# Graph-convolution kernel on one core: matmuls of zeros before the last messages, x and its bias moved into the prologue, indices four groups at a time, DVE's last messages and the branches reordered

## The chip, the cores and the metric

The kernel runs on one core of a Trainium2 chip. The metric is the device time of that core in microseconds (us), from start to end of one execution. The time before the change is 689.49 us, the median of three runs (688.67 to 693.09).

## The reference, cut to what matters

There are 3125 nodes with 256 features and 53125 edges, sorted by their target node `dst`. All is float32.

```
h1  = x @ aw_W + aw_b
C   = 0.5 * (cos(edge_weight * pi / 10) + 1)
Wf  = ssp(ssp(edge_attr @ m1_W + m1_b) @ m2_W + m2_b) * C      # ssp(v) = softplus(v) - log 2
agg = segment_sum(h1[src] * Wf, dst)
out = layernorm(x + ssp(agg @ o1_W + o1_b) @ o2_W + o2_b)
```

## The kernel before, in words

The edges are padded to 104 groups of 512 (`NG`, four tiles of 128 each), the nodes to 25 tiles of 128. There are three stages.

**Prologue.** SyncE (SP) issues all loads on one DMA queue (from L248). PE computes h1 in 13 units of two tiles (`h1(u)`, L512), DVE adds the bias of each (L772), and SP stores each unit to the DRAM tensor `h1_table` (L275). DVE has a small table `between` (L767) of other work to do between those units: the square of the cosine, and `clamp1(0)` and `act1(0)` of group 0. After the last unit PE writes four matmuls of zeros into PSUM (L642, semaphore `banks_open`), which lets ACT lay the bias of m2 there (`lay_bias`, L389). Then each of PE, ACT and DVE loads `widest_span`, a number read from the data, and branches: `If(widest_span < WIN): edges(True)`, `Else: edges(False)` (L449, L656, L920). `edges(False)` is a slow form for graphs whose edges spread widely; this data takes `edges(True)`, which stands first, so that the code of `edges(False)` has to be jumped over at its end.

**Edge loop.** In a step s of `edges` PE does `m2(s)` (16 matmuls, L542), `m1(s+2)` (8, L528), `sum_tiles(s-2)` (L557: sums messages of equal targets, each tile into 32 rows) and `place_tiles(s-3)` (L570: puts these rows at their place in a window of 64 nodes). ACT does the exp and ln of both softplus (L383, L370, L396, L375), copies the tile sums out (`copy_tiles`, L404) and lays the bias (L389). DVE does the clamps (`clamp2` L781, `clamp1` L754), the max with the linear part (`filt` L790, `act1` L762), the two selection matrices (`match_own` L814, `weigh_own` L826; `place_own` L821), `message` (L798: the filter times the gathered rows) and `add_own` (L808: the window's sum added to `agg`, at a start that `value_load` reads into a register, L863). POOL (GpSimd) gathers the rows of h1: `gather` (L334) is four indirect DMAs to a group, into one of four buffers `msg`. Their indices are copied for each group from `src_sb` to `idx_now` (`copy_indices`, L321). SP reloads the attributes every second group (L280). After group 8 or so SP issues the load of all of x into z (L287, 3200 KB), then the two output weights (L288, L289).

**The end of the edges and the output stage.** `last_messages` on DVE handles the last group in halves: four `value_load` first, then selection, clamps, `filt` and `message` (L888 on). PE's last `sum_tiles(103)` waits for these messages, then come `place_tiles` and the last `add_own`. When the gathers are done, POOL adds `o2_bias` to z, tile by tile (L351, semaphore `xb_ready`). The output stage runs over 7 chunks: `o1` on PE (L668), softplus on ACT and DVE (L461, L938, L470, L946), `o2` (L680), the sum with z (L956), the statistics (L961, L964), the norm (L483) and the store (L300).

Of the kernel before, what the change touches and what calls it, by code (L numbers as in the profile page):

```python
# [31 lines left out]
I32 = mybir.dt.int32  # L32
# [23 lines left out]
def gnn_resnorm_kernel(nc, x, xT, attrT, src, dst, dst_groups, edge_weight,  # L56
# [16 lines left out]
    with ExitStack() as ctx:  # L73
# [63 lines left out]
        idx_now = sb("idx_now", [P, 4, TILES], I32)  # L137
# [26 lines left out]
        x_loaded = sem("x_loaded")  # L164
# [82 lines left out]
        def _(sp):  # L247
# [22 lines left out]
            sp.dma_start(m2_sb[:, :, :], m2_W.rearrange("(k p) f -> p k f", p=P)).then_inc(m2_loaded, 16)  # L270

# [15 lines left out]
            sp.dma_start(z[:, :, :], x.rearrange("(t p) f -> p t f", p=P)).then_inc(x_loaded, 16)  # L287
# [20 lines left out]
        @block.gpsimd  # L308
        def _(pool):
            pool.memset(ident[:, :], 0.0).then_inc(consts_ready, 1)  # L310
            pool.wait_ge(consts_ready, 1)
            pool.affine_select(out=ident[:, :], in_=ident[:, :], compare_op=ALU.not_equal, fill=1.0, base=0,
                               pattern=[[-1, P]], channel_multiplier=1).then_inc(consts_ready, 1)
            pool.iota(iota_i[:, :], [[1, WIN]], base=0, channel_multiplier=0).then_inc(consts_ready, 1)
            pool.iota(part_i[:, :], [[0, 1]], base=0, channel_multiplier=1).then_inc(consts_ready, 1)
            nc.gpsimd.memset(agg[:, :, :], 0.0).then_inc(slow_added, 1)
            pool.wait_ge(edge_loaded, 48)

            def copy_indices(g, k):

                pool.tensor_copy(idx_now[:, k, :], src_sb[:, bass.ds(g * TILES, TILES)]).then_inc(idx_ready, 1)  # L321

            def gather(g, k, q, last=False):

                if positive(g - 3):
                    pool.wait_ge(msg_read, g - 3)
                if not last and positive(q + k // 3):

                    pool.wait_ge(gathered[(k + 1) % 4], q * (16 * TILES) + k // 3 * 16 * TILES)
                pool.wait_ge(idx_ready, g + 1)  # L330
                if not last:
                    copy_indices(g + 1, (k + 1) % 4)
                for j in range(TILES):
                    pool.indirect_dma_start(msg[:, k, j * F:(j + 1) * F], None, h1_table,  # L334
                                            bass.IndirectOffsetOnAxis(idx_now[:, k, j:j + 1], 0))\
                        .then_inc(gathered[k], 16)

            copy_indices(0, 0)
            pool.wait_ge(h1_stored, 16 * UNITS)
            for k in range(4):  # L340
                gather(k, k, 0)
            with pool.Fori(1, NG // UNROLL - 1) as q:
                for k in range(4):
                    gather(q * UNROLL + k, k, q)
            for k in range(4):
                gather(NG - UNROLL + k, k, NG // UNROLL - 1, last=(k == 3))

            pool.wait_ge(x_loaded, 16)
            pool.wait_ge(bias_loaded, 64)
            for t in range(NTILES):  # L350
                last = pool.tensor_tensor(z[:, t, :], z[:, t, :], o2_bias[:, :], ALU.add)  # L351
            last.then_inc(xb_ready, 1)

        @block.scalar
        def _(act):
# [93 lines left out]
            with act.If(widest_span < WIN):  # L449
                edges(True)  # L450
            with act.Else():
                edges(False)
# [47 lines left out]
        def _(pe):  # L500
# [47 lines left out]
            def sum_tiles(g, k, messages, u1_busy, tail):  # L548

                pe.wait_ge(msg_ready, messages)  # L550
# [105 lines left out]
            with pe.If(widest_span < WIN):  # L656
                edges(True)
            with pe.Else():
                edges(False)
# [33 lines left out]
        def _(dve):  # L693
# [73 lines left out]
            between = {6: square_cosine, H1_BEFORE_M1 + 1: lambda: clamp1(0, 0), H1_BEFORE_M1 + 2: lambda: act1(0, 0)}  # L767
            dve.wait_ge(bias_loaded, 64)
            for u in range(UNITS):
# [5 lines left out]
                if u in between:  # L775
                    between[u]()

# [106 lines left out]
            def last_messages(fits):  # L884

                g, k = NG - 1, (NG - 1) % UNROLL
                left = range(g - 3 if fits else g - 1, g + 1)
                start = [dve.value_load(base_i[0:1, n:n + 1], min_val=0, max_val=N) for n in left] if fits else []  # L888
                if fits:
                    match_own(g, k)  # L890
                    place_own(g, k)
                    weigh_own(g, k)
                    add_own(left[0], win_sum[left[0] % 2], start[0])
                for half in range(2):
                    clamp2(g, k, half)
                for half in range(2):
                    filt(g, k, half)
                    message(g, k, g // UNROLL, half)
                for i, n in enumerate(left):
                    if not fits:  # L900
                        add_all(n, n % UNROLL)
                    elif i > 0:
                        add_own(n, win_sum[n % 2], start[i])
# [16 lines left out]
            with dve.If(widest_span < WIN):  # L920
                edges(True)
            with dve.Else():
                edges(False)
# [56 lines left out]
            for c in range(CHUNKS + 2):  # L980
# [6 lines left out]
                if c == 1:  # L987
                    dve.wait_ge(xb_ready, 1)
# [52 lines left out]
```

## Time and profile before

| what | value |
|---|---|
| median of three runs | 689.49 us |
| the profiled execution | 689.88 us |
| its span, first to last instruction | 688.1 us (1.8 us lie around it) |
| PE busy | 651.3 us, 95% |
| DVE busy | 623.8 us, 91% |
| ACT busy | 594.6 us, 86% |
| POOL busy | 489.7 us, 71% |
| mean granted clock of TensorE | 0.98 |

Times of rows are microseconds from the start of the span. "Busy" is the share of time in which the engine had an instruction in work, so a busy engine may still be waiting inside of it. The granted clock is TensorE's: 1.00 is 2.4 GHz, 0.50 is 1.2 GHz.

### The profile page before, as it was taken

The page shows a single profiled execution, that of the slowest core. Times are in us where ns is not written, and L with a number is a line of the kernel's source. Part 1 is how long each engine was busy: PE and PEld are TensorE (multiplying, and loading weights), DVE is VectorE, ACT ScalarE, POOL GpSimd, SP SyncE. Part 2 cuts the span into 40 slices and gives each one's busy share as a digit, 9 for nine tenths or more (in the row PEclk, how much of TensorE's full clock was granted, in tenths as well). Part 3 has the DMA queues.
Part 4 walks back from the last instruction along what each step waited for, and adds up shares of the span by engine and source line. Part 5 has one row for each costly group of instructions (what it writes and reads, how often), then busy time and mean ns, then how long its engine had stood idle before and what let it go on. Part 6 is the DMA issues. An engine that isn't in the chain of part 4 may idle for free.

```text
span 688.1 us, 16158 instructions
## 1 busy us (share of the span) xinstructions
PE 651.3 (95%) x5264; PEld 490.0 (71%) x5264; DVE 623.8 (91%) x1095; ACT 594.6 (86%) x691; POOL 489.7 (71%) x554
## 2 busy tenths in 40 slices
PE   6989988999999999999999999999999999976992
PEld 5867766777777777777777777777777777753671
DVE  4569978999999999999999999999999999992785
ACT  2179978999999999999999999999999999961574
POOL 3068888878788878787888787878887878888000
PEclk9999998999999999999999999999999999996998
DMA  8643375434434343343434343443434343320022
GB/s 265 224 125 111 121 249 185 130 111 125 122 111 125 113 123 114 123 121 115 126 110 128 108 129 110 125 124 111 126 111 125 111 125 119 103 77 3 24 68 96
DMA packets 40759, 83.82 MB, mean 122 GB/s; under 512 B 8228, under 2 KB 19647, under 8 KB 40743
## 3 DMA queue, kind: packets, MB, share of 16 engines
q0 software_dynamic: 19968, 54.55, 26.0%
q1 hardware_dynamic: 20775, 29.07, 13.7%
q8 instruction: 8, 0.13, 0.1%
q14 instruction: 8, 0.07, 0.0%
HBM read 77.11 MB, written 6.48 MB: 121 GB/s over the span
## 4 chain that ended last, share of the span: by engine, by line
PE 87%; DVE 5%; ACT 3%; DMA 2%; issue 2%; DVEq 1%; POOL 0%; ACTq 0%; SPq 0%; POOLq 0%
PE psum L542 52%; PE psum L528 16%; PE psum L557 8%; PE psum L570 3%; PE psum L668 3%; PE psum L512 3%; PE psum L680 2%; DMA msg<-h_table,idx_now 1%; DMA xT_sb<-in_xT 1%; ACT e L375 1%; DVE msg L798 1%; DVE e L790 1%; DVE e L781 1%; DVE a L946 0%; DVE stats L961 0%
## 5 line engine op out<-in xcount | busy, mean ns | idle before, releaser
L334 POOL DMA_INDIRECT msg<-h_table,idx_now x416 | 441.7, 1062 | 112.2 <-issue 108.7
L542 PE MATMUL psum<-m_sb,a 128*128 128x256 f32 x1664 | 388.2, 386 | 1.4 <-ACT psum L389 1.2
L542 PEld LDWEIGHTS psum<-m_sb,a 128*128 128x128 f32 x1664 | 308.5, 190 | 50.3 <-issue 2.6
L798 DVE TENSOR_TENSOR msg<-e,msg 128x1024 f32<-128x1024 f32 (+1 forms) x105 | 127.4, 1214 | 5.3 <-DMA msg<-h_table,idx_now 5.0
L396 ACT ACTIVATE e<-e,half_one 128x1024 f32<-128x1024 f32 (+1 forms) x105 | 119.4, 1137 | 9.3 <-DVE e L781 9.2
L762 DVE SCALAR_TENSOR_TENSOR a<-psum,e 128x1024 f32<-128x1024 f32 x104 | 126.1, 1213 | 1.3 <-ACT e L375 1.2
L790 DVE SCALAR_TENSOR_TENSOR e<-psum,e 128x1024 f32<-128x1024 f32 (+1 forms) x105 | 126.7, 1206 | 0.6 <-ACT e L396 0.5
L375 ACT ACTIVATE e<-e,half_one 128x1024 f32<-128x1024 f32 x104 | 118.1, 1136 | 5.6 <-DVE e L754 5.6
L528 PE MATMUL psum<-att,m_sb 64*128 64x256 f32 x832 | 118.6, 404 | 4.0 <-ACT tiles_sb L404 4.0
L389 ACT ACTIVATE psum<-m_bias 128x1024 f32<-128x1024 f32 x104 | 106.8, 1028 | 14.5 <-PE psum L642 3.5
L370 ACT ACTIVATE e<-psum 128x1024 f32<-128x1024 f32 x104 | 106.5, 1024 | 14.1 <-PE psum L528 11.9
L383 ACT ACTIVATE e<-psum 128x1024 f32<-128x1024 f32 (+1 forms) x105 | 106.2, 1012 | 3.1 <-PE psum L542 2.9
L528 PEld LDWEIGHTS psum<-att,m_sb 64*128 64x128 f32 x832 | 72.5, 187 | 42.8 <-issue 37.6
L754 DVE TENSOR_SCALAR e<-e 128x1024 f32<-128x1024 f32 x104 | 72.3, 695 | 9.3 <-ACT e L370 4.2
L557 PE MATMUL psum<-msg,own_sel 128*32 128x256 f32 x832 | 67.3, 396 | 7.6 <-DVE msg L798 6.9
L781 DVE TENSOR_SCALAR e<-e 128x1024 f32<-128x1024 f32 (+1 forms) x105 | 72.2, 688 | 1.6 <-ACT e L383 1.6
L570 PEld LDWEIGHTS psum<-place,tiles_sb 128*32 128x32 f32 x1664 | 39.2, 112 | 18.6 <-issue 1.0
L557 PEld LDWEIGHTS psum<-msg,own_sel 128*32 128x32 f32 x832 | 16.5, 108 | 42.1 <-issue 32.9
L321 POOL COPY idx_now<-src_sb 128x4 int32 (+1 forms) x104 | 22.0, 212 | 30.8 <-DMA h_table<-h_sb 28.9
L570 PE MATMUL psum<-place,tiles_sb 128*32 128x64 f32 x1664 | 43.0, 222 | 0.1
L404 ACT ACTIVATE tiles_sb<-psum 128x256 f32<-128x256 f32 x104 | 38.4, 369 | 3.8 <-PE psum L557 3.8
L512 PE MATMUL psum<-aw_sb,xT_sb 128*128 128x256 f32 x100 | 25.5, 418 | 6.6 <-DMA xT_sb<-in_xT 6.2
(71 smaller groups left out, 336.9 us busy)
## 6 DMA issues: line engine op xcount, KB each, us to landing
att<-in_attrT SPq DMA_DIRECT2D x52, 256.0 KB, 2.8
msg<-h_table,idx_now POOLq DMA_INDIRECT x416
z<-in_x SPq DMA_DIRECT2D x1, 3200.0 KB, 16.0
h_table<-h_sb SPq DMA_DIRECT2D x12, 256.0 KB, 3.0
out<-z SPq DMA_DIRECT2D x5, 512.0 KB
xT_sb<-in_xT SPq DMA_DIRECT2D x1, 1152.0 KB, 10.0
xT_sb<-in_xT SPq DMA_DIRECT2D x2, 512.0 KB, 6.6
xT_sb<-in_xT SPq DMA_DIRECT2D x1, 1024.0 KB, 8.0
```

The lines of the kernel that those rows point to most:

```text
L334: pool.indirect_dma_start(msg[:, k, j * F:(j + 1) * F], None, h1_table, bass.IndirectOffsetOnAxis(idx_now[:, k, j:j + 1], 0))\
L370: nc.scalar.activation(e1[:, b, :], u1[b], ACT.Exp).then_inc(exp1_done, 1)
L375: nc.scalar.activation(e1[:, b, :], e1[:, b, :], ACT.Ln, bias=half_one[:, 0:1], scale=0.5)\
L383: nc.scalar.activation(part(e2[:, b, :], half), u2_part(b, half), ACT.Exp).then_inc(exp2_done, 1)
L389: nc.scalar.activation(u2[k % 2].rearrange("p a (t f) -> p (a t) f", f=F), m2_bias[:, :].unsqueeze(1).to_broadcast([P, TILES, F]), ACT.Copy)\
L396: nc.scalar.activation(part(e2[:, b, :], half), part(e2[:, b, :], half), ACT.Ln, bias=half_one[:, 0:1], scale=0.5).then_inc(ln2_done, 1)
L528: last = nc.tensor.matmul(u1[b][:, eh, h * HE:(h + 1) * HE], m1_sb[rows, h * P:(h + 1) * P], att[rows, k // 2, k % 2 * HE:(k % 2 + 1) * HE ...
L542: last = nc.tensor.matmul(u2[b][:, h, j * F:(j + 1) * F], a1[:, b, e0:e0 + P], m2_sb[:, kf, :], start=False, stop=(kf == KF - 1), skip_gro ...
L557: last = nc.tensor.matmul(tile_sum[(k + 1) % 2][j * TWIN:(j + 1) * TWIN, :], own_sel[:, k, j, :], msg[:, k, j * F:(j + 1) * F], start=True ...
L762: nc.vector.scalar_tensor_tensor(out=a1[:, b, :].rearrange("p (h e) -> p h e", h=KF), in0=u1[b], scalar=-LN2, in1=e1[:, b, :].rearrange("p ...
L790: nc.vector.scalar_tensor_tensor(out=e, in0=u2_part(b, half), scalar=-LN2, in1=e, op0=ALU.add, op1=ALU.max).then_inc(wf_ready, 1)
L798: nc.vector.tensor_tensor(rows, part(e2[:, k % 2, :], half), rows, ALU.mult).then_inc(msg_ready, 1)
```

## The change

- SP loads x in three pieces (8, 4 and 13 tiles) in the prologue, ahead of the stores of h1; the load after group 8 is gone. DVE, not POOL, adds `o2_bias` to z, in three instructions (`residual`), after units 8 and 9 of h1 and after the last unit.
- POOL copies the indices of four groups at once, so the loop is unrolled over eight groups. The wait for `h1_stored` stands ahead of each gather.
- Ahead of the last `sum_tiles(103)` PE executes 12 matmuls of zeros (128x128 by 128x512, bfloat16), as soon as `wf_ready` says that group 102 is through `filt`. They go to the PSUM bank of an even group, and nothing reads them.
- `last_messages` on DVE: the clamps of the two halves come first, the four `value_load` are spread between other instructions, and `filt` and `message` follow half by half.
- On PE, ACT and DVE the branches are turned round: `edges(False)` stands first and is jumped over at the start, `edges(True)` stands last.

```
--- before.py
+++ after.py
@@ -134,7 +134,7 @@
         a1 = sb("a1", [P, 2, KF * GE])
         e2 = sb("e2", [P, 2, TILES * F])
         msg = sb("msg", [P, 4, TILES * F])
-        idx_now = sb("idx_now", [P, 4, TILES], I32)
+        idx_now = sb("idx_now", [P, 2, UNROLL * TILES], I32)
         sel = sb("sel", [P, 2, TILES, WIN])
         agg = sb("agg", [P, KF, NP + WIN])
 
@@ -161,7 +161,8 @@
         o_loaded = sem("o_loaded")
         XT_CUTS = [0, 512, 1024, 2048, NP]
         xT_loaded = [sem(f"xT_loaded{i}") for i in range(4)]
-        x_loaded = sem("x_loaded")
+        X_CUTS = [0, 8, 12, NTILES]
+        x_loaded = [sem(f"x_loaded{i}") for i in range(3)]
         att_loaded = [sem(f"att_loaded{i}") for i in range(2)]
 
         consts_ready = sem("consts_ready")
@@ -268,6 +269,10 @@
             for c in range(2):
                 sp.dma_start(att[:, c, :], attrT[:, c * 2 * HE:(c + 1) * 2 * HE]).then_inc(att_loaded[c], 16)
             sp.dma_start(m2_sb[:, :, :], m2_W.rearrange("(k p) f -> p k f", p=P)).then_inc(m2_loaded, 16)
+            x_v = x.rearrange("(t p) f -> p t f", p=P)
+            for i in range(3):
+                a, b = X_CUTS[i], X_CUTS[i + 1]
+                sp.dma_start(z[:, a:b, :], x_v[:, a:b, :]).then_inc(x_loaded[i], 16)
 
             for u in range(UNITS):
                 n = min(2, NTILES - 2 * u)
@@ -284,7 +289,6 @@
                 for k in range(2):
                     attributes(q, k)
 
-            sp.dma_start(z[:, :, :], x.rearrange("(t p) f -> p t f", p=P)).then_inc(x_loaded, 16)
             sp.dma_start(o1_sb[:, :, :], o1_W.rearrange("(k p) f -> p k f", p=P)).then_inc(o_loaded, 16)
             sp.dma_start(o2_sb[:, :, :], o2_W.rearrange("(k p) f -> p k f", p=P)).then_inc(o_loaded, 16)
             with sp.Fori(4, NG // UNROLL) as q:
@@ -316,40 +320,41 @@
             nc.gpsimd.memset(agg[:, :, :], 0.0).then_inc(slow_added, 1)
             pool.wait_ge(edge_loaded, 48)
 
-            def copy_indices(g, k):
-
-                pool.tensor_copy(idx_now[:, k, :], src_sb[:, bass.ds(g * TILES, TILES)]).then_inc(idx_ready, 1)
-
-            def gather(g, k, q, last=False):
-
-                if positive(g - 3):
-                    pool.wait_ge(msg_read, g - 3)
-                if not last and positive(q + k // 3):
-
-                    pool.wait_ge(gathered[(k + 1) % 4], q * (16 * TILES) + k // 3 * 16 * TILES)
-                pool.wait_ge(idx_ready, g + 1)
-                if not last:
-                    copy_indices(g + 1, (k + 1) % 4)
+            BLOCK = UNROLL * TILES
+
+            def copy_indices(n, c):
+
+                pool.tensor_copy(idx_now[:, c, :], src_sb[:, bass.ds(n * BLOCK, BLOCK)]).then_inc(idx_ready, 1)
+
+            def gather(g, k, n, last=False):
+
+                if k % UNROLL == 0:
+                    pool.wait_ge(idx_ready, n + 1)
+                if k % UNROLL == 2 and not last:
+                    for i in range(UNROLL):
+                        if positive(n):
+                            pool.wait_ge(gathered[i], n * (16 * TILES))
+                    copy_indices(n + 1, 1 - k // UNROLL)
+                read = g - 3 if isinstance(g, int) else nc.snap(g - 3)
+                pool.wait_ge(h1_stored, 16 * UNITS)
+                if positive(read):
+                    pool.wait_ge(msg_read, read)
                 for j in range(TILES):
-                    pool.indirect_dma_start(msg[:, k, j * F:(j + 1) * F], None, h1_table,
-                                            bass.IndirectOffsetOnAxis(idx_now[:, k, j:j + 1], 0))\
-                        .then_inc(gathered[k], 16)
-
+                    i = k % UNROLL * TILES + j
+                    pool.indirect_dma_start(msg[:, k % UNROLL, j * F:(j + 1) * F], None, h1_table,
+                                            bass.IndirectOffsetOnAxis(idx_now[:, k // UNROLL, i:i + 1], 0))\
+                        .then_inc(gathered[k % UNROLL], 16)
+
+            turn = 2 * UNROLL
+            assert NG % turn == 0
             copy_indices(0, 0)
-            pool.wait_ge(h1_stored, 16 * UNITS)
-            for k in range(4):
-                gather(k, k, 0)
-            with pool.Fori(1, NG // UNROLL - 1) as q:
-                for k in range(4):
-                    gather(q * UNROLL + k, k, q)
-            for k in range(4):
-                gather(NG - UNROLL + k, k, NG // UNROLL - 1, last=(k == 3))
-
-            pool.wait_ge(x_loaded, 16)
-            pool.wait_ge(bias_loaded, 64)
-            for t in range(NTILES):
-                last = pool.tensor_tensor(z[:, t, :], z[:, t, :], o2_bias[:, :], ALU.add)
-            last.then_inc(xb_ready, 1)
+            for k in range(turn):
+                gather(k, k, k // UNROLL)
+            with pool.Fori(1, NG // turn - 1) as q:
+                for k in range(turn):
+                    gather(q * turn + k, k, q * 2 + k // UNROLL)
+            for k in range(turn):
+                gather(NG - turn + k, k, NG // UNROLL - 2 + k // UNROLL, last=(k >= UNROLL))
 
         @block.scalar
         def _(act):
@@ -446,10 +451,10 @@
                     copy_tiles(NG - 2, NG - 2)
                     copy_tiles(NG - 1, NG - 1)
 
-            with act.If(widest_span < WIN):
+            with act.If(widest_span > WIN - 1):
+                edges(False)
+            with act.Else():
                 edges(True)
-            with act.Else():
-                edges(False)
 
 
             def o_exp(c):
@@ -547,6 +552,11 @@
 
             def sum_tiles(g, k, messages, u1_busy, tail):
 
+                if tail and g == NG - 1:
+                    pe.wait_ge(wf_ready, NG - 1)
+                    for _ in range(12):
+                        nc.tensor.matmul(u2[NG % 2][:, 0, :], zeros_bf[:, 0:P], zeros_bf[:, :], start=True, stop=True,
+                                         skip_group_check=True)
                 pe.wait_ge(msg_ready, messages)
                 if tail:
                     pe.wait_ge(tiles_copied, g - 1)
@@ -653,10 +663,10 @@
                 for s in range(NG - UNROLL, NG + 3 if fits else NG + 2):
                     step(s, s % UNROLL, fits, s // UNROLL)
 
-            with pe.If(widest_span < WIN):
+            with pe.If(widest_span > WIN - 1):
+                edges(False)
+            with pe.Else():
                 edges(True)
-            with pe.Else():
-                edges(False)
 
 
             def o1(c):
@@ -764,7 +774,16 @@
                                                op0=ALU.add, op1=ALU.max).then_inc(a1_ready, 1)
 
 
-            between = {6: square_cosine, H1_BEFORE_M1 + 1: lambda: clamp1(0, 0), H1_BEFORE_M1 + 2: lambda: act1(0, 0)}
+            def residual(i):
+
+                a, b = X_CUTS[i], X_CUTS[i + 1]
+                dve.wait_ge(x_loaded[i], 16)
+                nc.vector.tensor_tensor(z[:, a:b, :], z[:, a:b, :],
+                                        o2_bias[:, :].unsqueeze(1).to_broadcast([P, b - a, F]), ALU.add)\
+                  .then_inc(xb_ready, 1)
+
+            between = {6: square_cosine, H1_BEFORE_M1: lambda: residual(0),
+                       H1_BEFORE_M1 + 1: lambda: (clamp1(0, 0), residual(1)), H1_BEFORE_M1 + 2: lambda: act1(0, 0)}
             dve.wait_ge(bias_loaded, 64)
             for u in range(UNITS):
                 n = min(2, NTILES - 2 * u)
@@ -774,6 +793,7 @@
                                         aw_bias[:, :].unsqueeze(1).to_broadcast([P, n, F]), ALU.add).then_inc(h1_ready, 1)
                 if u in between:
                     between[u]()
+            residual(2)
 
             def clamp2(g, k, half=None):
                 dve.wait_ge(exp2_done, count(g, half))
@@ -884,23 +904,31 @@
             def last_messages(fits):
 
                 g, k = NG - 1, (NG - 1) % UNROLL
-                left = range(g - 3 if fits else g - 1, g + 1)
-                start = [dve.value_load(base_i[0:1, n:n + 1], min_val=0, max_val=N) for n in left] if fits else []
+
+                def window_start(n):
+                    return dve.value_load(base_i[0:1, n:n + 1], min_val=0, max_val=N) if fits else None
+
                 if fits:
                     match_own(g, k)
+                clamp2(g, k, 0)
+                first = window_start(g - 3)
+                clamp2(g, k, 1)
+                if fits:
                     place_own(g, k)
                     weigh_own(g, k)
-                    add_own(left[0], win_sum[left[0] % 2], start[0])
-                for half in range(2):
-                    clamp2(g, k, half)
-                for half in range(2):
-                    filt(g, k, half)
-                    message(g, k, g // UNROLL, half)
-                for i, n in enumerate(left):
-                    if not fits:
+                    add_own(g - 3, win_sum[(g - 3) % 2], first)
+                filt(g, k, 0)
+                starts = [window_start(g - 2)]
+                message(g, k, g // UNROLL, 0)
+                starts.append(window_start(g - 1))
+                filt(g, k, 1)
+                starts.append(window_start(g))
+                message(g, k, g // UNROLL, 1)
+                for i, n in enumerate((g - 2, g - 1, g)):
+                    if fits:
+                        add_own(n, win_sum[n % 2], starts[i])
+                    elif i > 0:
                         add_all(n, n % UNROLL)
-                    elif i > 0:
-                        add_own(n, win_sum[n % 2], start[i])
 
             dve.wait_ge(cut_ready, 1)
             dve.wait_ge(windows_ready, 1)
@@ -917,10 +945,10 @@
                     step(s, s % UNROLL, fits, s // UNROLL)
                 last_messages(fits)
 
-            with dve.If(widest_span < WIN):
+            with dve.If(widest_span > WIN - 1):
+                edges(False)
+            with dve.Else():
                 edges(True)
-            with dve.Else():
-                edges(False)
 
 
             steps = [0]
@@ -985,7 +1013,7 @@
                 if c < CHUNKS:
                     o_act(c)
                 if c == 1:
-                    dve.wait_ge(xb_ready, 1)
+                    dve.wait_ge(xb_ready, 3)
                 if 1 <= c <= CHUNKS:
                     o_sum(c - 1)
```

## Rows read from the trace of the kernel before

**Rows 1.** Windows, stretch: busy us (instructions) of each engine, PEclk, DMA share, GB/s

```profile
100.00:120.00 20.00, 16.25 (x111) 11.64 (x109) 17.47 (x28) 15.12 (x17) 16.39 (x18) 0.83 0.68 216
...
200.00:300.00 100.00, 100.00 (x870) 75.89 (x869) 99.04 (x164) 97.46 (x111) 80.39 (x91) 1.00 0.39 119
...
625.00:630.00 5.00, 1.97 (x6) 1.17 (x4) 0.29 (x1) 0.00 (x0) 5.00 (x8) 0.50 0.04 10
```

**Rows 2.** Chain that ended last, m2(101): start, us, what

```profile
600.05 3.65 PE psum L542 x16
```

**Rows 3.** Timeline, m2(2) and m2(47): start, us, engine, line

```profile
47.60 3.72 PE L542 MATMUL psum<-m_sb,a 128*128 128x256 f32 x16
...
302.58 3.72 PE L542 MATMUL psum<-m_sb,a 128*128 128x256 f32 x16
```

**Rows 4.** Timeline, the load of x and what waited, with idle before and releaser

```profile
91.75 0.44 SPq L287 DMA_DIRECT2D z<-in_x  x1
...
92.23 7.38 SPq L288 DMA_DIRECT2D o_sb<-in_o_W  x1
...
100.58 1.23 DVE L798 TENSOR_TENSOR msg<-e,msg 128x1024 f32<-128x1024 f32 x1 [4.01 <-DMA msg<-h_table,idx_now]
...
105.04 2.08 PE L528 MATMUL psum<-att,m_sb 64*128 64x256 f32 x8 [3.75 <-ACT tiles_sb L404]
```

**Rows 5.** Timelines of POOL, DVE and PE, before the load of x

```profile
69.43 1.88 POOL L334 DMA_INDIRECT msg<-h_table,idx_now  x1 [0.30 <-issue]
...
74.44 1.22 DVE L798 TENSOR_TENSOR msg<-e,msg 128x1024 f32<-128x1024 f32 x1 [0.53 <-DMA msg<-h_table,idx_now]
...
80.80 3.69 PE L542 MATMUL psum<-m_sb,a 128*128 128x256 f32 x16
...
92.07 3.72 PE L542 MATMUL psum<-m_sb,a 128*128 128x256 f32 x16
```

**Rows 6.** Timeline of the prologue's end

```profile
29.08 0.69 DVE L772 TENSOR_TENSOR h_sb<-psum,aw_bias 128x512 f32<-128x512 f32 x1 [3.16 <-PE psum L512]
...
34.45 1.09 DVE L772 TENSOR_TENSOR h_sb<-psum,aw_bias 128x512 f32<-128x512 f32 x2
...
35.69 1.02 PE L642 MATMUL psum<-zeros_bf 128*128 128x512 bf16 x4 [0.61 <-DVE h_sb L772]
...
37.72 0.19 POOL L321 COPY idx_now<-src_sb 128x4 int32<-128x4 int32 x1 [28.95 <-DMA h_table<-h_sb]
...
39.70 0.69 DVE L754 TENSOR_SCALAR e<-e 128x1024 f32<-128x1024 f32 x1 [4.15 <-ACT e L370]
```

**Rows 7.** Windows of the prologue, columns as in rows 1

```profile
12.00:24.00 12.00, 11.61 (x60) 10.05 (x59) 7.28 (x17) 2.65 (x3) 0.00 (x0) 1.00 1.04 384
24.00:36.00 12.00, 11.39 (x60) 9.15 (x59) 6.37 (x11) 2.17 (x2) 0.00 (x0) 1.00 0.37 123
```

**Rows 8.** Page, DMA issues: count, KB each, us to landing

```profile
z<-in_x SPq DMA_DIRECT2D x1, 3200.0 KB, 16.0
```

**Rows 9.** Timeline of the last messages and the start of the output stage

```profile
613.87 19.62 POOL L351 TENSOR_TENSOR z<-z,o_bias 128x256 f32<-128x256 f32 x25
...
616.18 0.32 DVE L814 TENSOR_TENSOR own_sel<-iota,rel 128x128 f32<-128x128 f32 x1 [1.11 <-PE psum L557]
...
621.58 1.11 DVE L798 TENSOR_TENSOR msg<-e,msg 128x512 f32<-128x512 f32 x1
...
622.74 1.08 PE L557 MATMUL psum<-msg,own_sel 128*32 128x256 f32 x8 [6.75 <-DVE msg L798]
...
625.18 0.29 DVE L808 TENSOR_TENSOR agg<-agg,psum 128x128 f32 x1 [0.48 <-PE psum L570]
...
628.06 8.92 PE L668 MATMUL psum<-agg,o_sb 128*128 128x384 f32 x16 [3.03 <-issue]
```

**Rows 10.** Chain, the first o1 (8 of 128x384) and the third (8 of 128x512)

```profile
628.06 5.47 PE psum L668 x8
...
640.32 3.43 PE psum L668 x8
```

## The prediction

> **What bounds the kernel now.** I read the windows first, then the chain that ended last, then the timelines of the stretches that differ from the rest. Through the loop PE is busy all the time at the full granted clock, with DVE at 99% and ACT at 97% right behind [rows 1]. The chain runs through PE alone there [rows 2], and the 54 groups from m2(47) to m2(101) give (600.05 - 302.58) / 54 = 5.509 us each [rows 2, 3]. Nothing in this change makes that group shorter, so what it can win lies where the loop is disturbed and around it.
>
> There are three such places. (a) From m2(2) to m2(101) 552.45 us pass, 99 groups at 5.509 are 545.4, so 7.05 us are lost inside the loop [rows 2, 3]. They fall where x is loaded: a message waits 4.01 us for its gather, PE waits 3.75 us after it and then works at 1.2 GHz for a while, so that the mean clock of that stretch is 0.83 [rows 1, 4]. (b) After the loop PE idles 6.75 us until the last message is there [rows 9], its clock is down to 0.50 [rows 1], and the last add to agg ends at 625.47. (c) PE then does nothing until 628.06, although o1 needed only that add; the profile gives this as "issue", 3.03 us since the last matmul [rows 9]. The first o1 takes 5.47 us for 8 matmuls of 384 columns, the third 3.43 us for 8 of 512 [rows 10]; by columns 384 at full clock are 2.6 us.
>
> **The change, part by part.** The sum is made against the profiled execution (689.88 us, 0.39 above the median of the three runs, which is 0.06%).
>
> Load of x and its bias, prologue side. DVE gets 8 + 4 tiles = 3072 elements per partition before the last unit of h1. A two-input instruction of 1024 elements takes 1.22 us [rows 5], and back to back the start of the next comes 1.13 later, so the two cost 3.3 us. From 29.08 to the end at 35.54 DVE has some 1.5 us of idle time between the units of h1 (after the 3.16 that end with unit 8), so h1_ready(13) comes 1.7 us later, and with it banks_open, ACT's bias, and the gathers, which waited for the last store of h1 until 37.72 [rows 6]. The third residual (3328 elements, 3.5 us) lies in the 4.15 us in which DVE waits for exp1(1) [rows 6]; if that cover were gone it would cost up to 3.5. SP passes three loads (3.3 MB) ahead of the stores of h1. From 12 to 24 us the DMA engines are full at 384 GB/s, from 24 to 36 they are 37% busy [rows 7]. x at that rate needs 8.5 us, and (1 - 0.37) * 12 = 7.6 us are free before 36; with the 1.7 us of delay it fits just about. Were x as slow as in the loop (16.0 us to land, [rows 8]), the stores would end 7.5 us late; PE's own later start of 3.1 covers a part, 3 to 5 would show. And SP stood 7.38 us at the issue behind the load of x [rows 4]; here the stores of h1 stand there, and they have until 36. I take nothing beyond the 1.7; bounds 0 to 5.
>
> Branches, start. All three engines now jump over the slow form at the start. The price is that of the jump at the end, at most PE's 3.03 us of idleness [rows 9]. ACT and PE reach it while the bias is laid; about 1.0 us of bias hides part of it, then exp1(1), clamp, ln, act1(1) and m2(1) follow one another without slack. DVE's jump lies under the third residual. I take +1.4 (bounds 0, if the target is at hand, and 3).
>
> Branches, end. The gap goes: o1 starts when agg is done, 628.06 - 625.5 = 2.55 us sooner [rows 9] (bounds 0 and 2.55). The Trainium skill (Runtime: NRT & Kernel Launch, "Instruction fetch mechanics") says that code is prefetched in sequence only, and that a taken branch out of the window has to fetch first. By that rule both the gap at the end and the price at the start are real; without it (the gap as plain issue time) both terms would be zero and the sum 1.15 us higher.
>
> Load of x, loop side. The 7.05 us of (a) go, but for 0.15 of the first groups: -6.9 (bounds -7.05, and +9 by the first rival). The output weights (512 KB) are still loaded there: 1.4 us of DMA at 384 GB/s, which is inside the gathers' lead.
>
> Indices. Per group one copy of 0.19 us [rows 6] leaves POOL three times in four; waits come in. POOL is not on the chain, so 0.
>
> Last messages. Before, DVE's message(102) ended at 615.07, then it stood 1.11 us in value_load until 616.18 [rows 9]; 25 adds of POOL ran beside it and everything up to the end of message(103) at 622.69 took 7.6 us. Now: message(102) 614.9; match 615.15; first half clamp (half of 0.69) 615.5, second 615.85; place, weigh, add_own 616.6; filt 617.2; message 617.9; filt 618.5; message 619.2, each half at about 0.6; the loads hide behind these, 0.15 more for what doesn't: 619.3. Then sum_tiles 0.6, the copy 0.4, place_tiles 0.4, add 0.3 at full clock plus handovers: agg ends at 621.2 instead of 625.47. That is -4.3 (bounds -5 and -2.5, if each value_load shows).
>
> Zero matmuls. They start at about 616. Four of this shape took 1.02 us [rows 6], so twelve take at most 3.1 and end at 619.1, before the last messages are there; they delay nothing. They leave less than 1 us of PE's 6.75 idle us. Both times that the clock is low in these rows PE had stood still before, 3.75 and 6.75 us [rows 1, 4, 9]. So o1 of chunk 0 takes 2.6 instead of 5.47: -2.85 (bounds -2.85 and 0; below nothing, the matmuls could delay the sum by 0.5). The sums at full clock are in the -4.3.
>
> Sum: +1.7 +1.4 -6.9 -4.3 -2.55 -2.85 = -13.5; 689.88 - 13.5 = **676.4 us**.
>
> **Rivals.** (1) *The gathers become the bound* (slower than before). Before x was loaded, POOL was not ahead. One of its gather instructions takes 1.88 instead of 0.95 us where it runs beside DVE's two clamps, and then the message waits 0.53 us for its data [rows 5]. From m2 at 80.80 to m2 at 92.07, two groups, are 11.27 us [rows 5], 5.635 each, where 5.509 is PE's own. The stall by the load of x gave POOL a lead that then held to the end. Without the stall that pattern may last: 0.126 to 0.16 us in each of 95 groups, +12 to +15 on 676.4, that is 688.4 to 691.6; I take 0.15, 690.7, above the 689.88 of before. The new prologue speaks against it: PE starts 3.1 us later, POOL only 1.7, so POOL has 1.4 us more lead, and a copy less. It decides from a POOL group longer than 5.509 on average; to be slower than before it needs 0.142 us more than that, all through. The Trainium skill (SBUF — State Buffer, "SBUF: two separate sides") calls the port that DVE and GpSimd share an exclusive lock, and says that descriptors of GpSimd's DMAs can't be written while DVE holds it. The 1.88 us agree.
>
> (2) *The clock falls all the same*, for zeros may not count as work. Nothing in these rows shows what zeros do. Then the sums take 0.9 and o1 2.85 more: 676.4 + 3.7 = 680.1.
>
> (3) *The prologue is short of DMA*: x holds up the stores, the first gathers come late: +3, 679.4. For it speaks the full DMA up to 24 us, against it the 37% after [rows 7].
>
> (4) *The gap before o1 stays*, since it isn't the jump: then the price at the start is missing too, 676.4 + 2.55 - 1.4 = 677.6.
>
> **How the numbers follow.** Forecast 0.62, rival 1 0.13 (half of it above 689.88), rival 2 0.07, rival 3 0.12, rival 4 0.06. The forecast's own terms give 673.5 (no price of the jump, DVE's tail at its best) to 679. The range 673 to 684 takes in rivals 2 to 4 and a rival 1 that ends after half of the loop; the 690 of its full form, about 0.1, and combined misses are left out. About 1% (7 us) is what a measurement of this kernel can tell from no change: faster by over 1% is all below 682.6, 0.87; within 1% rival 1 in full, 0.10; slower 0.03, if not every second group but nearly each has such a long gather, 0.93 us more at a time.
>
> **What would show it.** The window 100 to 120 at clock 1.00, no wait of a message for a gather, m2(101) - m2(2) at 545.5 us (rival 1: 555 and more, with many waits of L798 for the DMA). m2(2) at 50.7 instead of 47.60; PE and ACT with gaps of issue at 38 to 42. The zeros end before the last L557; L557 starts 3.4 us sooner after the last m2, clock 1.00 to the end, the first o1 at 2.6 us and within 0.1 us of the last add. The forecast is wrong above 682 by the loop, and below 673 if the prologue costs nothing at all.

## The result, and the profile after

The changed kernel takes 687.5 us (median of 13 runs), the kernel before 689.96 us (13 runs beside them); the ratio is 0.9947, 95% interval 0.9926 to 0.9968. That is 0.5% faster where 2.0% was forecast, outside the range of 673 to 684. The ratio leaves out one run of the changed kernel that took 698.85 us, of which there is no trace; its other twelve took 686.5 to 688.3 us. The profiled executions have spans of 686.3 and 688.1 us.

The loop is as clean as forecast. The window in which x was loaded before now has a busy PE and clock 1.00 (windows of the changed kernel, columns as in [rows 1]). The end of the prologue, where the clock was 1.00 before, now has a low one, and the tail has it as before:

```profile
38.00:40.00 2.00, 0.00 (x0) 0.00 (x0) 1.95 (x1) 2.00 (x3) 0.00 (x0) 0.50 0.72 220
...
100.00:120.00 20.00, 20.00 (x183) 15.16 (x182) 19.84 (x35) 19.56 (x23) 15.57 (x17) 1.00 0.47 145
...
625.00:630.00 5.00, 4.31 (x41) 2.56 (x34) 0.58 (x2) 0.38 (x1) 0.00 (x0) 0.50 0.00 0
```

Timeline of PE at the start of the changed kernel (matmuls of zeros, m2(0) in two pieces, m2(1), m2(2)):

```profile
36.56 1.30 PE L652 MATMUL psum<-zeros_bf 128*128 128x512 bf16 x4 [2.02 <-DVE h_sb L791]
42.27 1.62 PE L547 MATMUL psum<-m_sb,a 128*128 128x256 f32 x3 [4.41 <-issue]
45.31 5.68 PE L547 MATMUL psum<-m_sb,a 128*128 128x256 f32 x13 [1.41 <-issue]
...
51.98 3.72 PE L547 MATMUL psum<-m_sb,a 128*128 128x256 f32 x16
...
56.70 3.50 PE L547 MATMUL psum<-m_sb,a 128*128 128x256 f32 x15
```

m2(2) starts at 56.70 instead of 47.60 [rows 3]. PE stands 4.41 and again 1.41 us without waiting for anything the profile shows (before, the first of these places had a wait of 1.21 us for ACT's bias, and the second none). m2(0) is at clock 0.50 but for its end: its 16 matmuls take 7.3 us, where m2(1) takes 3.7.

Timeline of the tail of the changed kernel (m2(103), the last gather, zeros, the last messages, first o1):

```profile
612.77 3.72 PE L547 MATMUL psum<-m_sb,a 128*128 128x256 f32 x16
...
618.08 2.76 PE L558 MATMUL psum<-zeros_bf 128*128 128x512 bf16 x12
...
618.36 0.95 POOL L344 DMA_INDIRECT msg<-h_table,idx_now  x1 [0.30 <-issue]
...
621.92 0.69 DVE L818 TENSOR_TENSOR msg<-e,msg 128x512 f32<-128x512 f32 x1 [2.44 <-DMA msg<-h_table,idx_now]
...
624.11 0.98 PE L567 MATMUL psum<-msg,own_sel 128*32 128x256 f32 x8 [3.26 <-DVE msg L818]
...
626.43 0.29 DVE L828 TENSOR_TENSOR agg<-agg,psum 128x128 f32 x1 [0.47 <-PE psum L580]
...
626.86 8.35 PE L678 MATMUL psum<-agg,o_sb 128*128 128x384 f32 x16 [0.59 <-DVE agg L828]
```

And of the kernel before, m2(103), which the rows ahead do not have:

```profile
610.44 1.78 PE L542 MATMUL psum<-m_sb,a 128*128 128x256 f32 x7
```

DVE is ready for the first half of the last messages at 619.48, as meant, but the last gather instruction has only ended at 619.31 and its data lands 2.6 us later. So PE stands 3.26 us after the zeros, and the clock falls once more, in the window 624 to 625. The chain gives the first o1 4.93 us:

```profile
626.73 0.14 issue
626.86 4.93 PE psum L678 x8
```

Stretch by stretch, after less before:

| stretch | before | after | difference | forecast |
|---|---|---|---|---|
| start to m2(2) | 47.60 | 56.70 | +9.10 | +3.1 |
| m2(2) to m2(103) | 562.84 | 556.07 | -6.77 | -6.9 |
| m2(103) to the end of the last add | 15.03 | 13.95 | -1.08 | -4.3 |
| last add to the first o1 | 2.59 | 0.14 | -2.45 | -2.55 |
| first o1 | 5.47 | 4.93 | -0.54 | -2.85 |
| the rest of the span | 54.57 | 54.51 | -0.06 | 0 |
| span | 688.1 | 686.3 | -1.8 | -13.5 |

The first stretch also holds how early the loads at the very start landed, which differs from one profile to the next: DVE's bias of unit 8 of h1 starts at 29.08 before and at 28.54 here, and between 27.88 and 29.29 over all profiles of this document. Counted from that instruction, m2(2) comes 18.52 us later before and 28.16 us later here, which is +9.64.

### The profile page after: what moved, and what is told of

It is laid out like the page before. It is cut to its first block, busy times and chain, and to the rows that moved or that the text cites. A ratio compares the mean times of both kernels' runs of the same rounds, so it can differ in the third digit from the quotient of the medians.

```text
span 686.3 us, 15991 instructions
## 1 busy us (share of the span) xinstructions
PE 653.2 (95%) x5276; PEld 491.2 (72%) x5276; DVE 628.9 (92%) x1098; ACT 594.4 (87%) x691; POOL 461.3 (67%) x451
## 4 chain that ended last, share of the span: by engine, by line
POOL 48%; issue 24%; DMA 11%; PE 10%; DVE 3%; ACT 1%; SPq 1%; POOLq 1%; DVEq 0%; ACTq 0%
POOL msg L344 48%; DMA msg<-h_table,idx_now 10%; PE psum L678 3%; PE psum L547 2%; PE psum L690 2%; PE psum L517 2%; DMA xT_sb<-in_xT 1%; PE psum L533 1%; POOL idx_now L327 1%; DVE a L974 1%; DVE z L781 0%; DVE stats L989 0%; ACT z L488 0%; DVE h_sb L791 0%; ACT e L466 0%
## 5 line engine op out<-in xcount | busy, mean ns | idle before, releaser
L344 POOL DMA_INDIRECT msg<-h_table,idx_now x416 | 449.6, 1081 | 156.2 <-issue 115.9
L533 PEld LDWEIGHTS psum<-att,m_sb 64*128 64x128 f32 x832 | 71.8, 186 | 39.0 <-issue 34.1
L801 DVE TENSOR_SCALAR e<-e 128x1024 f32<-128x1024 f32 (+1 forms) x105 | 71.8, 685 | 8.1 <-ACT e L388 8.1
L828 DVE TENSOR_TENSOR agg<-agg,psum 128x128 f32 x104 | 29.2, 281 | 1.9 <-PE psum L580 1.9
```

The source lines that it names most:

```text
L344: pool.indirect_dma_start(msg[:, k % UNROLL, j * F:(j + 1) * F], None, h1_table, bass.IndirectOffsetOnAxis(idx_now[:, k // UNROLL, i:i + 1 ...
L533: last = nc.tensor.matmul(u1[b][:, eh, h * HE:(h + 1) * HE], m1_sb[rows, h * P:(h + 1) * P], att[rows, k // 2, k % 2 * HE:(k % 2 + 1) * HE ...
```

## The experiments

"Loop" is m2(2) to m2(103). All times are medians; the kernel before took 689.7 to 690.0 beside these. A name that begins with a_ is the changed kernel with one thing altered, with b_ the kernel before, d_ and f_ build on both.

**a_pe_back.** PE's `If` alone is turned back:

```
-            with pe.If(widest_span > WIN - 1):
-                edges(False)
-            with pe.Else():
-                edges(True)
+            with pe.If(widest_span < WIN):
+                edges(True)
+            with pe.Else():
+                edges(False)
```

> The changed kernel with PE's branch alone as before (fits form first). Theory 1, PE's jump at the start is what costs (two stretches of issue, 4.41 and 1.41 us, and the low clock that goes with them): m2(2) starts near 50.5 instead of 56.70, the gap before the first o1 comes back (+2.5), the sum is 3 to 4 us faster than the changed kernel, 684. Theory 2, the low clock comes from the residuals on DVE that let PE stand before the matmuls of zeros: m2(2) stays above 54 and the sum is 0 to 1 us slower than the changed kernel, 688.

698.64 us, ratio to before 1.012 (1.009 to 1.015): 11 us slower than the changed kernel. The first half of theory 1 holds, m2(2) starts at 50.70, 6.0 us sooner (5.75 counted from unit 8). But the loop takes 568.39 us, 12.3 more, which neither theory expected. The waits of this kernel name it (who waited for whom, us in total, times, longest):

```profile
DVE msg L818 <- DMA msg<-h_table,idx_now: 25.2, 49, 2.5
```

In the changed kernel it is one wait, of 2.4 us. A stretch of its timeline shows the pattern of [rows 5], now all through the loop:

```profile
309.29 1.95 POOL L344 DMA_INDIRECT msg<-h_table,idx_now  x1 [0.30 <-PE psum L567]
...
309.53 0.68 DVE L801 TENSOR_SCALAR e<-e 128x1024 f32<-128x1024 f32 x1
310.13 0.28 DVE L834 TENSOR_TENSOR own_sel<-iota,rel 128x128 f32<-128x128 f32 x1
310.34 0.68 DVE L764 TENSOR_SCALAR e<-e 128x1024 f32<-128x1024 f32 x1
...
314.32 1.22 DVE L818 TENSOR_TENSOR msg<-e,msg 128x1024 f32<-128x1024 f32 x1 [0.48 <-DMA msg<-h_table,idx_now]
```

The gather instruction, 0.95 us by itself, runs into both clamps and ends 0.22 us after the second; five instructions later the message waits 0.48. 48 of the 416 gather instructions take more than 1.7 us here, from 56 to 613 us; in the changed kernel it is six, all before 95 us.

**b_x.** The kernel before, with the three loads of x and `residual` as in the diff and the old load and adds of POOL gone.

> The kernel before with x and its bias in the prologue alone. Theory 1: m2(2) at 49.5 to 51 instead of 47.60, m2(2) to m2(101) 545.5 instead of 552.45, total 4 to 5 us faster than before, 685. Theory 2: clock down at 37 us, m2(2) at 54, total about the same as before, 690. The rival of the prediction, gathers as the bound: m2(2) to m2(101) at 555 or more, total 692 or more.

696.57 us, ratio 1.008 (1.005 to 1.011). m2(2) at 50.47, the loop 569.29, 49 messages wait, 23.4 us: the rival of the prediction. By itself the move of x makes this kernel 6 to 7 us slower. DVE's bias of unit 8 and PE at the start:

```profile
27.99 0.69 DVE L780 TENSOR_TENSOR h_sb<-psum,aw_bias 128x512 f32<-128x512 f32 x1 [3.16 <-PE psum L511]
...
36.23 0.81 PE L641 MATMUL psum<-zeros_bf 128*128 128x512 bf16 x3 [2.24 <-DVE h_sb L780]
38.25 6.51 PE L541 MATMUL psum<-m_sb,a 128*128 128x256 f32 x16 [1.21 <-ACT psum L388]
```

m2(0) begins only 0.33 us later than before, but unit 8 was 1.09 us earlier here, so from there on m2(0) is 1.42 us late. It comes after a stand of 2.24 us, runs at the low clock and takes 6.5 instead of 3.7 us. From unit 8 to m2(2) are 22.48 us, 3.96 more than before.

**b_branches.** The kernel before, with all three branches turned round.

> The kernel before with the three branches turned round alone. Theory 1: PE stands 4 to 6 us after the matmuls of zeros in the prologue and the clock falls; m2(2) at 52 to 55, the gap before the first o1 gone (-2.5): total 2 to 5 us slower than before, 693. Theory 2: the jump costs at most 1.4 us at the start, total 1 us faster, 689.

702.26 us in the median, but four runs spread from 693.7 to 706.9, so no ratio is given. In the profile PE stands 4.54 and 1.39 us at the start and m2(2) is at 54.68, 7.1 later (8.0 counted from unit 8). The gap before o1 is gone. The loop takes 567.6 with 41 waiting messages, in spite of the load of x inside of it, so which pattern it falls into differs here from run to run, as I read the spread; only one of the four runs has a trace.

**a_no_zeros.** The 12 matmuls left out (12 made 0).

> The changed kernel without the 12 matmuls of zeros. Theory 1, they did not reach over the wait and so bring nothing for o1: same time as the changed kernel within 0.7 us, the first o1 at 1.2 GHz in both. Rival, they saved part: the last sums at the low clock too, 1 us or more slower.

686.57 us, ratio 0.9954 (0.9937 to 0.9972), against 0.9947 of the changed kernel: the same. In the changed kernel the zeros bring nothing: from m2(103) to the end of the last add are 14.03 us without them and 13.95 with them, and the first o1 takes 4.22 us without them and 4.93 with them, since the clock is back at 1.00 by 628 there and only at about 631 with them.

**a_back_hold.** a_pe_back and one added wait on PE:

```
+                if edge and s == 0 and fits:
+                    pe.wait_ge(gathered[0], 16 * TILES)
                 if not edge or s < NG:
                     m2(s, k, halves=edge and s == NG - 1)
```

> PE's branch as before (as in a_pe_back), and a wait added: PE starts m2(0) only when the four gathers of group 0 have landed. Theory 3, what decides the loop is POOL's lead over PE, and the late start of the changed kernel bought it: m2(2) at 56 to 59 instead of 50.70, but m2(2) to m2(103) 556 to 558 instead of 568.4, with few messages waiting for gathers; total 688 to 692, 7 us or more faster than a_pe_back in spite of the wait. Rival, the loop's length comes from the place of the branch or the code (alignment, fetching): the loop stays near 568, total 704.

693.19 us. PE starts 8.9 us later than in a_pe_back, and the kernel is 5.5 us faster. The loop takes 556.07, one message waits. The branch is in the same place in both, so the loop's length goes with the time at which PE starts against POOL and not with the branch: the time that PE loses at the start is what the changed kernel pays for a loop of 556. In the middle of the loop (group 48) a message starts 3.5 us after the end of its last gather instruction in this kernel and in the changed one, 6.2 in the kernel before, and 1.9 in a_pe_back.

**a_back_order.** a_pe_back, and in each step of DVE:

```
                     match_own(s - 1, (k - 1) % UNROLL)
+                    place_own(s - 1, (k - 1) % UNROLL)
                 if not edge or s + 1 < NG:
                     clamp1(s + 1, k + 1)
                 if mid and fits:
-                    place_own(s - 1, (k - 1) % UNROLL)
                     weigh_own(s - 1, (k - 1) % UNROLL)
```

> PE's branch as before, and in each step DVE does place_own between the two clamps instead of after them. Theory 4, POOL loses up to 0.95 us when a gather instruction runs into two clamps that follow within 0.13 us, and gets through when the space between them is 0.3: gather instructions of 1.8 us and more are gone, m2(2) to m2(103) at 556 to 559 instead of 568.4, total 684 to 688 instead of 698.6. Rival, the gathers are the bound by themselves: 49 messages wait as before, total within 1 us of 698.6.

685.18 us, ratio 0.9912 (0.9882 to 0.9942): 13.5 us faster than a_pe_back by one instruction moved past another. The loop takes 556.65, four messages wait. Gather instructions of more than 1.7 us fall from 48 to 2 (at 50.7 and 71.8, the longest 2.9 us); between 120 and 600 us their mean falls from 1097 to 1066 ns. The two groups of gathers, of a_pe_back and of this kernel:

```profile
L344 POOL DMA_INDIRECT msg<-h_table,idx_now x342 | 375.0, 1097 | 101.1 <-issue 82.3 <-PE psum L567 9.4 <-DMA msg<-h_table,idx_now 6.1
```

```profile
L344 POOL DMA_INDIRECT msg<-h_table,idx_now x350 | 373.2, 1066 | 103.5 <-issue 93.9 <-DMA msg<-h_table,idx_now 6.1 <-POOL idx_now L327 3.3
```

**d_tail_order.** a_back_order, and PE's last two steps behind the join:

```
-                for s in range(NG - UNROLL, NG + 3 if fits else NG + 2):
+                for s in range(NG - UNROLL, NG + 1 if fits else NG + 2):
...
             with pe.Else():
                 edges(False)
+            with pe.If(widest_span < WIN):
+                for s in range(NG + 1, NG + 3):
+                    step(s, s % UNROLL, True, s // UNROLL)
```

> As a_back_order, and PE's last two steps (the matmuls of zeros, the last sum_tiles, the last two place_tiles) stand behind the join of the branches, so that PE jumps over the slow form before it waits for the last messages. Theory: the 2.9 us of issue ahead of the first o1 are gone, 2.5 us faster than a_back_order, 682 to 685. Rival: the fetch comes later anyway and the gain is below 1 us.

681.31 us, ratio 0.9862 (0.9833 to 0.9891): the fastest, beside f_best and d_old_indices, which are no different. PE now jumps where it would stand anyway, and the zeros come so late that they reach over the last messages:

```profile
615.65 4.22 PE L558 MATMUL psum<-zeros_bf 128*128 128x512 bf16 x11 [3.07 <-issue]
616.35 0.69 DVE L821 TENSOR_TENSOR msg<-e,msg 128x512 f32<-128x512 f32 x1 [2.44 <-DMA msg<-h_table,idx_now]
...
619.80 0.64 PE L567 MATMUL psum<-msg,own_sel 128*32 128x256 f32 x8
...
622.01 6.25 PE L681 MATMUL psum<-agg,o_sb 128*128 128x384 f32 x16 [0.59 <-DVE agg L831]
```

The clock is still 1.00 when they begin, falls at about 616.2 while they run, and is back at 1.00 from about 619.6 on, before they are through (windows):

```profile
616.00:618.00 2.00, 2.00 (x7) 0.71 (x5) 1.55 (x3) 0.00 (x0) 0.00 (x0) 0.55 0.00 0
...
619.00:620.00 1.00, 1.00 (x7) 0.27 (x9) 0.00 (x0) 0.00 (x0) 0.00 (x0) 0.70 0.00 0
```

So the first o1 takes 2.83 us (chain), where without zeros (d_no_zeros, below) it takes 4.29. Zeros do count. They also cost: both halves of the message are done at 618.5, and PE comes to the sum at 619.80.

**b_messages.** The kernel before, with `last_messages` as in the diff.

> The kernel before with the new last_messages alone. Here the last gather is early (it ended at 613.85, 3.4 us after m2(103) began). Theory, the last messages were late in the changed kernel only for want of their gather: from m2(103) to the last L557 10 us or less instead of 12.30, total 2 to 3.5 us faster than before, 687. Rival, each value_load shows wherever it stands: 12 us as before, total the same as before.

689.69 us, ratio 0.9988 (0.9973 to 1.0003): nothing. The premise was wrong: in this run the last gather ended at 616.82, not early, and the message waited 2.49 us for it. From m2(103) to the last sum are 13.1 us. What the new order is worth without that wait is not shown by any run. The traces show one thing more. In the steady part of this loop a message starts 1.9 us after its last gather instruction, as in a_pe_back and b_x:

```profile
301.40 1.24 POOL L334 DMA_INDIRECT msg<-h_table,idx_now  x1 [0.30 <-issue]
...
304.57 1.22 DVE L798 TENSOR_TENSOR msg<-e,msg 128x1024 f32<-128x1024 f32 x1
```

Yet no message waits from group 10 to group 98, and from group 16 to group 88 a group takes 5.51 us. The loop code is that of the kernel before, whose messages start 6.2 us after their gathers. So a short distance alone does not make the loop long, and the same loop settles at different distances in different profiles; what decides is where the gather instructions fall against DVE's clamps. Why one profile settles in one place and one in another stays open.

**d_no_zeros.** d_tail_order without the zeros.

> d_tail_order without the 12 matmuls of zeros. In d_tail_order they are at work when the last messages come, and the first o1 takes 2.83 us at full clock. Theory: without them the clock stays down, the first o1 takes 4.4 to 5.5 us and the last sums 0.6 longer, but the last sum_tiles starts 1.3 us sooner (it no longer stands behind them): 1 to 2.5 us slower than d_tail_order (681.3), 683. Rival: they bring nothing, time within 0.5 us.

684.63 us, 3.3 slower than d_tail_order. From m2(103) to the end of the first o1 it takes 19.36 instead of 18.40 us, so the zeros that reach over the wait are worth 1.0 us: up to the start of the last add they lose 0.5 (15.14 against 14.63), and in o1 they give back 1.5. The rest, 2.2 us, is a loop of 558.40 instead of 556.22, with 28 messages waiting, and has nothing to do with the zeros that I can name.

**d_old_indices.** d_tail_order with `copy_indices` and `gather` of the kernel before.

> d_tail_order with the indices copied for every group, as before. Theory, POOL saves some 0.05 us in a group by the change, and with the two clamps apart it is not the bound either way: within 1 us of 681.3. Rival: the copies bring POOL's group back over PE's 5.51, messages wait all through, m2(2) to m2(103) above 560: 686 or more.

681.73 us, the same. The loop takes 555.98. Copying for four groups at once brings nothing.

**d_x_old.** d_tail_order with the load of x and POOL's adds as before.

> d_tail_order with x loaded after group 8 and its bias added by POOL at the end, as before. Theory: m2(2) back near 48, but a stall of 6 to 7 us when x is loaded, and POOL's 19 us of adds beside the last messages: 2 to 5 us slower than d_tail_order, 684 to 686. Rival: prologue and loop cancel, within 1 us of 681.3.

684.55 us, 3.2 slower: once the clamps stand apart, the move of x pays. The profiled execution of d_x_old is its slowest (689.20, the other four 684.2 to 685.0), so its rows are read with that in mind. In the profiles m2(2) starts at 47.33 instead of 50.22, the loop takes 560.67 instead of 556.22, and the last add starts at 624.16 instead of 621.58. POOL has its lead here (its last gather ends at 611.39) and no half of a message waits, but the zeros do harm: they begin at 616.94 at the low clock and PE is through them only at 622.17, while both halves are there from about 619.5. In this profile the output stage loses some 5 us more: a clamp of DVE at 628.59 takes 2.88 us while POOL adds the bias, PE stands 2.83 us after it, and the clock falls again. Whether that happens in the four faster runs no trace shows.

**f_best.** d_tail_order, zeros split (12 ahead of the join, 6 behind), and for the last group

```
+                        .then_inc(last_half if isinstance(g, int) and g == NG - 1 and j >= 2
+                                  else gathered[k % UNROLL], 16)
```

with the first half waiting for two gathers only.

> d_tail_order with 12 matmuls of zeros ahead of the join (PE's sequencer jumps while they run), 6 behind it, and a semaphore of its own for the second half of the last gather, so that the first half of the last messages waits for two of its four transfers. Theory: the last message 1.4 us sooner, the last sum_tiles not behind zeros, clock 1.00 from the loop to the output stage: last L567 at 617.1 instead of 619.80, 2 to 3 us faster than d_tail_order, 678 to 679.5. Rival: the transfers of the four gathers land together, or the zeros get in the way: within 0.7 us of 681.3.

681.76 us: no gain. The first half no longer waits (615.50), but the second does, until 618.06; the clock stays at 1.00 all through, and yet the last sum starts at 619.70, since PE came out of its jump 1.54 us after the first zeros and had six more to do. The loop was 558.39.

## Why the prediction was wrong, by its steps

The term that was mis-sized most is the price of the branches at the start (+1.4, measured +6.0), and the overlap that was wrong is that of the gathers: the sum let the loop and the last messages run free of them. A right size alone would not have saved the forecast: with PE's branch turned back, m2(2) stands at 50.70 as forecast, and the kernel takes 698.64 us.

- *Load of x, loop side* (-6.9, measured -6.77): right as a number, and by luck as to its cause: in b_x, which moves x alone, the loop gets 6.5 us longer, not shorter. *Branches, end* (-2.55, measured -2.45): right; the gap is that of PE's jump (it comes back with 2.93 us in a_pe_back and with 4.49 in a_back_hold). The traces agree with the rule weighed there (Trainium skill, Runtime: NRT & Kernel Launch, "Instruction fetch mechanics", that a taken branch out of the prefetched code has to fetch): the stands at the start and the end go with the place of the jump. Only their size at the start was not the one that I had read at the end.
- *Branches, start* (+1.4, bounds 0 and 3): this is the step that failed first. It measured +6.0 (56.70 less the 50.70 of a_pe_back; 5.75 counted from unit 8). I took the price of the jump at the end, 3.03 us, and let the laying of the bias hide part of it. PE stands 4.41 us instead of the 1.21 of a_pe_back, then 1.41 again after three matmuls, and the 16 matmuls of m2(0) take 7.3 instead of 6.4 us.
- *Load of x, prologue side* (+1.7): +2.87 in b_x, or +3.96 counted from unit 8. DVE's delay was right: from unit 8 to the last bias of h1 it needs 1.42 us more. The other 2.8 us come from the clock, which falls after PE has waited for the residuals. That a wait in the prologue costs clock I had only thought of at the end.
- *Last messages* (-4.3, measured -1.08): the instructions of DVE went as worked out (first half ready at 619.48, 6.7 us after m2(103); the stand of 1.11 us ahead of `match_own`, which the row puts down to PE and the prediction to the four loads, is gone), but the sum left out the gather, and this wait is the step that failed there. POOL's last instruction ended 3.4 us after m2(103) had begun before, and 6.5 us after it here. The lead that POOL had after the load of x was hiding it in that profile, which the prediction says of the loop and forgot at its end. In b_messages, with the load of x in the same place, POOL didn't have it.
- *Zero matmuls* (-2.85, measured -0.54): that zeros can give the first o1 the full clock is right (d_tail_order: 2.83 us), but here they ended 3.26 us before the messages came. The -0.54 is not theirs, since without them (a_no_zeros) the first o1 takes 4.22 us. Rival 2, zeros that don't count, is refuted; its outcome came by the wait.
- *Rival 3*, the stores of h1 held up by x, came true in part: the first gather starts 4.50 us after DVE's last bias of h1 in the changed kernel, 2.52 before. No message waited for it, but it took from POOL's lead.
- *Indices* (0): right (d_old_indices).
- *Rival 1*, gathers as the bound, had a chance of 0.13. It is the main thing in this kernel. Its price of 12 to 15 us was right: 12.3 in a_pe_back. In the changed kernel it does not appear only because PE lost 9 us at the start. I had counted on 1.4 us more lead for POOL (PE 3.1 later, POOL 1.7). In a_pe_back PE is 3.10 later and the first gather 2.61, so it was 0.5. No run with the two clamps in their old order has both a start near the 3.1 us forecast and a free loop. In a_pe_back two clamps with 0.13 us between them hold a gather up until after the second, and one instruction between them mends it. With that the rule on the port as an exclusive lock agrees (Trainium skill, SBUF — State Buffer, "SBUF: two separate sides").

The forecast of each stretch was made by itself, and the stretches are tied by the place of POOL against PE and DVE: in a_pe_back, less waiting at the start was paid for with more in the loop.

## What to carry to other kernels

Where a producer of data runs at nearly the pace of its consumer (POOL's four gathers take 5.0 us where nothing holds them up, 44.11 to 49.10 in the changed kernel, and 5.63 on average in the loop of a_pe_back, against PE's 5.51), a stall that looks like pure loss may be what gives it its lead; before removing it, ask what the producer's pace is without it. A wait may pay, as the 8.9 us of a_back_hold do, but look for what slows the producer first: here one DVE instruction moved between two others is worth 13.5 us. Put a jump where the engine stands idle anyway, as d_tail_order does while PE waits for the last messages, and not where work is waiting behind it.

## What was not expected of the hardware

- PE's clock fell in the prologue after a stand of only 2.0 to 2.2 us, at about 37.2, where the stands at the two falls in the kernel before were 3.75 and 6.75 us. The place is not fixed: in d_tail_order, with the same stand of 2.24, the clock is still 1.00 from 38 to 39 and falls after that, and m2(0) takes 5.38 us there, 6.44 in a_pe_back. In f_best it stayed up over a stand of 1.54 us.
- After the jump at the start PE stood twice, 4.4 to 4.7 and 1.4 to 1.6 us, with three matmuls between (changed kernel, a_no_zeros and b_branches alike). ACT's jump at the start did not show at all: its exp1(1) follows the bias at once, at 39.81.
- The rows of a gather land 2.6 us after POOL's instruction has ended (618.36 + 0.95 = 619.31 to 621.92) at the tail of the changed kernel. Inside the loop they need less: messages that waited started 1.8 us after it (309.29 is followed by the group's last gather, 311.54 + 0.95 = 312.49 to 314.32, in a_pe_back). No run shows why the last group takes longer.
